# Decoder layer on one core: one part of the K split done by TensorE, and the expert stage in tiles of 128 slots

## What was changed

K's split: ScalarE reads K's bank once for the first bf16 part; TensorE then adds minus the identity times that part (plus the bias in it) into the same bank, as a bf16 product of 512 columns; ScalarE reads the bank a second time into `K32` (new item `k`), and the bank stays taken until that read. GpSimd's first subtraction of `S` goes. The stage strings, those of the first steps, and the places of the self-attention's items are laid out anew.

The expert stage: tiles of 128 slots (35 in place of 21). All experts' matrices are loaded once, from steps 30 and 31 on, in three transfers. The gathered rows are now the held operand and the weights the moving one, so the hidden values come out by row, and are turned by four transposes a tile, which VectorE copies out. Lists of slots, gathers and results have more buffers. The shapes of the tables that find a tile's expert follow.

The K split and the stage strings:

```diff
...
-SLOT = 256
+SLOT = 128
 REGION = 2048
 TILES = (2 * T + E * (SLOT - 1)) // SLOT
 ROW, DEST, WEIGHT, COLS = 0, 1, 2, 4
 NOWHERE = 2 * T + 512
-WB, YB, XB = 3, 4, 4
+YB, XB, TB = 6, 8, 4
+MOST = (T + SLOT - 1) // SLOT
+LISTS = [range(0, 1), range(1, 2), range(2, 4)] + [range(j, min(j + 4, TILES)) for j in range(4, TILES, 4)]
+LIST_OF = [k for k, tiles in enumerate(LISTS) for _ in tiles]
...
 BASE = [
-    "b E V0 +",
-    "m m V1 T0 O",
-    "m m V2 T1",
-    "m m K0 T2 A",
-    "m m K1 P0_0 S0",
-    "m m K2 P0_1 S1",
-    "m m P1_0 P0_2",
-    "m m S2 P1_1",
-    "m m M1 P1_2",
-    "m m R1 D",
-    "m m",
-    "m m",
+    "b E V0",
+    "m m T0 O",
+    "m m V1",
+    "m m K0 A",
+    "k0 m m T1 P0_0 + S0",
+    "m m V2 P1_0",
+    "m m T2 K1",
+    "k1 m m P0_1 + S1",
+    "m m M1 K2",
+    "k2 m m R1 P1_1 P0_2",
+    "m m + S2",
+    "m m P1_2 D",
     "m m N"]
 BASE_FIRST = [
-    "M0 E V0 R0 V1 V2 T0 O T1 T2 A + K0 B",
-    "m m K1 P0_0",
-    "m m K2 S0 P0_1 P0_2",
...
                     n, g = w + 2, i[0]
                     cols = slice(g * GW, (g + 1) * GW)
 
-                    pool.wait_ge(k_ready, n * G + g + 1)
-                    chain(nc.gpsimd.tensor_tensor(K32[:, cols], K32[:, cols], kpart[:, 0, cols], ALU.subtract))
+                    pool.wait_ge(rest_ready, n * G + g + 1)
...
-                    nc.scalar.activation(K32[:, cols], src, ACT.Identity, bias=bias[:, 1:2])
+                    held[g] = 5 + k
                     nc.scalar.activation(kpart[:, 0, cols], src, ACT.Identity, bias=bias[:, 1:2]
                                          ).then_inc(k_ready, 1)
+                elif kind == "k":
+                    n, g = w + 2, i[0]
+
+                    act.wait_ge(rest_mm, n * G + g + 1)
+                    nc.scalar.activation(K32[:, g * GW:(g + 1) * GW], PS[:, held[g], :], ACT.Identity, bias=bias[:, 1:2]
+                                         ).then_inc(rest_ready, 1)
                 elif kind == "V":
...
                                             ctxT[:, g * GT:(g + 1) * GT, :].rearrange("d k p -> d (k p)"),
-                                            start=True, stop=True)
+                                            start=True, stop=False, skip_group_check=True)
+                    held[i[0]] = 5 + k
                 elif kind == "V":
                     if i[0] == 0:
                         pe.wait_ge(ctxT_ready, (w + 2) * G)
@@ -1115,6 +1129,15 @@
                             scores(w, 1)
                         elif kind == "N":
                             scores(w + 1, 0)
+                        elif kind == "k":
+                            n, g = w + 2, i[0]
+                            if n == 0 and g == 0:
+
+                                pe.wait_ge(minus_made, 1)
+
+                            pe.wait_ge(k_ready, n * G + g + 1)
+                            nc.tensor.matmul(PS[:, held[g], 0:GW], minus16[:], kpart[:, 0, g * GW:(g + 1) * GW],
+                                             start=False, stop=True, skip_group_check=True).then_inc(rest_mm, 1)
                         elif kind == "W" and i[0] == 0:
                             pe.wait_ge(wsum_in, 1)
                             nc.tensor.matmul(PS[:, 0, 0:4], ones[:], wsum[:], start=True, stop=True).then_inc(wsum_done, 1)
...
```

The weights' loading, and TensorE's part of the expert stage:

```diff
...
                     sp.dma_start(g1[:, 0:n], scr_rows[:, t0:t0 + n, :]).then_inc(cx_in, 16)
+                elif kind == "XW":
+                    if i[0] == 0:
+
+                        sp.wait_ge(scores_ready, (B - 2) * KT)
+                        sp.dma_start(wd[:], w_down.rearrange("e (f p) d -> p (e f) d", p=FP)).then_inc(wd_in, 16)
+                    elif i[0] == 1:
+
+                        sp.wait_ge(scores_ready, (B - 1) * KT)
+                        sp.dma_start(wg[:], w_gate.rearrange("e d f -> d e f")).then_inc(wg_in, 16)
+                    else:
+
+                        for g in range(G):
+                            sp.wait_ge(kst_in[(B - 1) % KB][g], ((B - 1) // KB + 1) * 16 * CMB)
+                        sp.dma_start(wu[:], w_up.rearrange("e d f -> d e f")).then_inc(wu_in, 16)
...
                 row = sp.value_load(table[0:1, 0, j:j + 1], min_val=0, max_val=(E + 1) * REGION - SLOT)
-                sp.dma_start(listed[:, j], scr_slot[bass.ds(row, SLOT)].rearrange("(p h) c -> p h c", h=2)
-                             ).then_inc(list_in[j], 16)
-
-            def load_expert(j):
-                wb = j % WB
-                if j >= WB:
-
-                    sp.wait_ge(down_mm, j - WB + 1)
-                e = sp.value_load(table[0:1, 1, j:j + 1], min_val=0, max_val=E - 1)
-                sp.dma_start(wg[:, wb], w_gate[bass.ds(e, 1)].rearrange("e d f -> (e d) f")).then_inc(ew_in[wb], 16)
-                sp.dma_start(wu[:, wb], w_up[bass.ds(e, 1)].rearrange("e d f -> (e d) f")).then_inc(ew_in[wb], 16)
...
+
+            def gate(j, e):
+                if j == 0:
+                    pe.wait_ge(wg_in, 16)
+                pe.wait_ge(xsT_ready, j + 1)
+                if j >= 2:
+
+                    pe.wait_ge(silu_ready, j - 1)
+                nc.tensor.matmul(PS[:, j % 2, 0:F], xsT[:, j % TB, :], wg[:, bass.ds(e, 1), :].rearrange("d e f -> d (e f)"),
+                                 start=True, stop=True).then_inc(g_mm, 1)
+
+            def up(j, e):
+                if j == 0:
+                    pe.wait_ge(wu_in, 16)
+                if j >= 2:
+
+                    pe.wait_ge(h_ready, j - 1)
+                nc.tensor.matmul(PS[:, 2 + j % 2, 0:F], xsT[:, j % TB, :], wu[:, bass.ds(e, 1), :].rearrange("d e f -> d (e f)"),
+                                 start=True, stop=True).then_inc(u_mm, 1)
+
+            def turn_hidden(j):
+                pe.wait_ge(h_ready, j + 1)
                 if j >= 1:
 
-                    pe.wait_ge(h_ready, 2 * (j - 1) + half + 1)
-                for w, at, done in ((wg, 2 * half, g_mm), (wu, 2 * half + 1, gu_mm)):
-                    for q in range(2):
-                        f = 2 * half + q
-                        last = nc.tensor.matmul(PS[0:FP, at, q * SLOT:(q + 1) * SLOT], w[:, j % WB, f * FP:(f + 1) * FP],
-                                                xsT[:, j % 2, :], start=True, stop=True)
-                    last.then_inc(done, 1)
-
-            def down(j):
-                pe.wait_ge(h_ready, 2 * (j + 1))
+                    pe.wait_ge(hT_ready, j)
+                for f in range(FT):
+                    last = nc.tensor.transpose(PS[0:FP, 5, f * SLOT:(f + 1) * SLOT], hs[:, j % 2, f * FP:(f + 1) * FP], I32[:])
+                last.then_inc(h_mm, 1)
+
+            def down(j, e):
+                if j == 0:
+                    pe.wait_ge(wd_in, 16)
+                pe.wait_ge(hT_ready, j + 1)
                 if j >= 2:
 
-                    pe.wait_ge(y_ready, 2 * (j - 1))
-                for h in range(2):
-                    for f in range(FT):
-                        last = nc.tensor.matmul(PS[:, 5 + j % 2, h * D:(h + 1) * D], hT[:, j % 2, f, h * 128:(h + 1) * 128],
-                                                wd[:, j % WB, f, :], start=(f == 0), stop=(f == FT - 1))
+                    pe.wait_ge(y_ready, j - 1)
+                for f in range(FT):
+                    last = nc.tensor.matmul(PS[:, 6 + j % 2, 0:D], hT[:, j % 2, f, :],
+                                            wd[:, bass.ds(e, 1), f, :].rearrange("p e d -> p (e d)"),
+                                            start=(f == 0), stop=(f == FT - 1))
                 last.then_inc(down_mm, 1)
 
+            pe.wait_ge(table_ready, 1)
+            expert = [expert_of(0)]
             turn_slots(0)
+            turn_slots(1)
             for j in range(TILES):
-                gate_up(j, 0)
+                gate(j, expert[j])
+                if j >= 1:
+                    turn_hidden(j - 1)
+                up(j, expert[j])
                 if j + 1 < TILES:
-                    turn_slots(j + 1)
-                gate_up(j, 1)
+                    expert.append(expert_of(j + 1))
+                if j + 2 < TILES:
+                    turn_slots(j + 2)
                 if j >= 1:
-                    down(j - 1)
-            down(TILES - 1)
+                    down(j - 1, expert[j - 1])
+            turn_hidden(TILES - 1)
+            down(TILES - 1, expert[TILES - 1])
...
```

VectorE's part of it, with the buffer waits left out:

```diff
...
 
+            def hidden(j):
...
+                v.tensor_tensor(hs[:, j % 2, :], sg[:, j % 2, :], PS[:, 2 + j % 2, 0:F], ALU.mult).then_inc(h_ready, 1)
...
+                v.tensor_copy(hT[:, j % 2].rearrange("p f s -> p (f s)"), PS[0:FP, 5, :]).then_inc(hT_ready, 1)
...
```

More of the change, by code:

```diff
@@ L121 @@
 BASE_TURN = [
[L122 to L124 removed]
+    "M0 E V0 R0 V1 V2 T0 O T1 T2 A + K0 k0 B",
+    "m m m m K1 k1 P0_0",
+    "m m m m K2 k2 S0 P0_1 P0_2",
     "m m m m P1_0 S1",
@@ L137 @@
 CHAIN = {
[8 rows of a table removed]
[8 rows of a table added]
 CHAIN_3 = {
```

(133 more changed lines are left out.)

56 lines of the change are left out of this document (23 added, 33 removed), and 31 rows, old and new, of tables (CHAIN, EXTRA, FIRST).

## The program it belongs to

```python
x = x + _L0_attn_ref(_layernorm(x, axis=-1), wq, wk, wv, wo)      # quantised self-attention, 16 heads of 8
x = x + _L0_xattn_ref(_layernorm(x, axis=-1), ctx_1024, mask, Wq, bq, Wkv, bkv, Wo, bo)
x = x + _L0_ffn_ref(_layernorm(x, axis=-1), router_w, w_gate, w_up, w_down)

# cross-attention: Q 56 rows, K and V 1500 rows of each of 32 batch entries
attn = jnp.einsum('bhqd,bhkd->bhqk', Q, K) * scale
attn = jnp.where(key_padding_mask[:, None, None, :], -jnp.inf, attn)
attn = jax.nn.softmax(attn, axis=-1)
out = jnp.einsum('bhqk,bhkd->bhqd', attn, V)

# experts: T = 1792 rows, 8 experts of width 448, the best two for each row
for e in range(E):
    h = jax.nn.silu(x @ w_gate[e]) * (x @ w_up[e])
    out = out + combine[:, e:e + 1] * (h @ w_down[e])
```

## The kernel as it stood

| | before |
|---|---|
| median of three executions | 1352.08 us |
| the profiled execution | 1346.21 us, span 1344.4 us |
| mean granted TensorE clock | 0.868 of full |
| PE (TensorE products) busy | 1001.4 us, 74% |
| DVE (VectorE) | 809.5 us, 60% |
| ACT (ScalarE) | 649.1 us, 48% |
| POOL (GpSimd) | 657.4 us, 49% |
| 500 to 800 us: PE, DVE, ACT, POOL busy | 238.4, 210.5, 165.2, 151.7 us; clock 0.91 |
| 1160 to 1200 us: PE busy | 18.0 us; clock 0.71 |

### Its profile

One profiled execution on the slowest core, in us unless ns is written; L12 is line 12 of the kernel. 1 busy time (PEld: TensorE's weight loads), 2 busy tenths in 40 slices (PEclk: granted clock), 3 DMA queues, 4 the chain that ended last, 5 costly groups with the idle time before them and its releaser, 6 DMA issues.

```text
span 1344.4 us, 38751 instructions
## 1 busy us (share of the span) xinstructions
PE 1001.4 (74%) x16211; PEld 620.4 (46%) x16211; DVE 809.5 (60%) x1697; ACT 649.1 (48%) x1007; POOL 657.4 (49%) x664
## 2 busy tenths in 40 slices
PE   2345878888778887887788778878778987369883
PEld 1213544444444454544444444444445555258673
DVE  3666657877667766776767677757757565312222
ACT  3304534565546554655565556556555565123331
POOL 2766434646444644464446445645542650345552
PEclk9657777898879888898898989889999898679997
DMA  8432323333433343334333334344434320144554
GB/s 154 126 99 65 80 68 100 99 102 97 109 97 102 98 115 97 102 97 109 97 107 102 106 97 121 94 111 126 125 92 122 92 67 20 32 107 136 139 139 106
DMA packets 167328, 136.14 MB, mean 101 GB/s; under 512 B 58706, under 2 KB 161458, under 8 KB 167154
## 3 DMA queue, kind: packets, MB, share of 16 engines
q1 hardware_dynamic: 158930, 128.51, 35.1%
q0 software_dynamic: 3712, 4.66, 1.7%
q10 hardware_dynamic: 4512, 0.49, 0.4%
HBM read 47.81 MB, written 5.96 MB: 40 GB/s over the span
## 4 chain that ended last, share of the span: by engine, by line
PE 38%; DVE 18%; POOL 11%; DMA 10%; issue 9%; SPq 6%; ACT 6%; ACTq 2%; POOLq 0%; DVEq 0%
PE PS L970 8%; DVE mthird L1459 8%; PE PS L1003 6%; PE PS L1029 5%; PE PS L1010 5%; PE PS L953 4%; SPq L547 3%; DMA Kst<-kpart 3%; PE PS L994 3%; DMA Qs<-shift 2%; DMA xs<-scr_norm,listed 2%; ACT kpart L824 2%; POOL K L703 2%; PE PS L1157 2%; ACT probs L801 2%
## 5 line engine op out<-in xcount | busy, mean ns | idle before, releaser
L1459 DVE TENSOR_REDUCE mthird<-PS 120x1 f32<-120x500 f32 x768 | 481.0, 672 | 267.9 <-PE PS L1029 265.1
L801 ACT ACTIVATE probs<-PS 125x896 f32<-125x896 f32 x384 | 347.9, 922 | 198.4 <-PE PS L953 100.1
L1029 PE MATMUL PS<-Kst,Qs 62*56 62x500 bf16 x1536 | 210.6, 444 | 103.0 <-DMA Kst<-kpart 57.3
L970 PE MATMUL PS<-probs,V 125*17 125x112 f32 x6144 | 253.0, 289 | 37.4 <-ACT probs L801 37.0
L703 POOL TENSOR_TENSOR K<-K,kpart 128x512 f32<-128x512 f32 x96 | 112.0, 1167 | 343.4 <-ACT kpart L824 343.4
L970 PEld LDWEIGHTS PS<-probs,V 125*17 125x17 f32 x6144 | 139.4, 104 | 153.1 <-ACT probs L801 100.7
L953 PE MATMUL PS<-Qs,Kst 64*128 64x56 bf16 x6144 | 158.0, 192 | 4.7 <-DMA Qs<-shift 4.6
L953 PEld LDWEIGHTS PS<-Qs,Kst 64*128 64x128 bf16 x6144 | 113.4, 98 | 91.3 <-issue 75.7
L1029 PEld LDWEIGHTS PS<-Kst,Qs 62*56 62x56 bf16 x1536 | 53.8, 103 | 164.2 <-DVE mthird L1459 77.4
L1010 PE MATMUL PS<-Wv,ctxT 128*125 128x128 f32 x768 | 116.8, 301 | 9.0 <-ACT V L833 8.9
L833 ACT COPY V<-PS 125x512 f32<-125x512 f32 x96 | 56.2, 587 | 129.4 <-PE PS L1010 129.4
(11 more groups left out here) (208 smaller groups left out, 1106.8 us busy)
## 6 DMA issues: line engine op xcount, KB each, us to landing
Kst<-kpart SPq DMA_DIRECT2D x576, 128.0 KB, 2.5
cbuf<-ctx SPq DMA_DIRECT2D x32, 750.0 KB
wg<-w_gate SPq DMA_DIRECT2D x21, 224.0 KB, 2.7
wu<-w_up SPq DMA_DIRECT2D x21, 224.0 KB, 3.3
wd<-w_down SPq DMA_DIRECT2D x21, 224.0 KB, 3.9
Qs<-qpart SPq DMA_DIRECT2D x42, 56.0 KB, 2.0
Kst<-ones SPq DMA_DIRECT2D x6, 384.0 KB
back<-scr_pair SPq DMA_DIRECT2D x8, 224.0 KB, 3.5
```

The lines of the kernel that those rows point to most:

```text
L801: nc.scalar.activation(probs[:, kt % 2], PS[0:KP, 2 * (kt % 2):2 * (kt % 2) + 2, 0:4 * PC], ACT.Exp, scale=SCALE).then_inc(probs_ready, 1)
L970: last = nc.tensor.matmul(PS[32 * c:32 * c + VC, 4, r * PC:(r + 1) * PC], V[:, b % 2, kt, j, :], pr[:, j * PC:(j + 1) * PC], start=(kt == ...
L1029: last = nc.tensor.matmul(bk[a * SIDE:a * SIDE + S, 0:GK].rearrange("q (k p) -> q k p", p=KP), Qs[side, c % 2, j, at:at + S], Kst[side, n ...
L1459: v.tensor_reduce(mthird[:, u, g:g + 1], bk[0:MP, 0:GK], AX.X, ALU.max).then_inc(max_taken, 1)
```

## Measured

New time over old: 0.9636, so faster.

The kernel after took 1298.18 us (median of four, 1296.45 to 1302.21) beside 1347.3 us of the kernel before on the same chips: ratio 0.9636, 95% interval 0.9578 to 0.9695, so some 49 us less. The prediction was 1325 us. The profiled execution has a span of 1294.6 us where it had 1344.4 us, and a mean granted clock of 0.902 where it had 0.868.

What follows compares the result with a forecast made beforehand. TensorE was taken as the fullest engine, though waiting for a ring bank or `Kst` in the steps, and as pacing the expert tiles. Steps 7 + 24 - 2 - 3 = 26 us, 1352 to 1326 us; predicted 1325 us, range 1280 to 1362.

Steps and rivals of the forecast that it cites:

- The layout of the steps: In the steps: new stage strings spread the ring's units and give late K parts room; 20 of 103 us waited by maxima's products.
- 18 us of TensorE: In the steps: the new bf16 product, 0.25 us times 96, is 24 us, of which perhaps 18 us lie on the path.
- 10 us of held bank: In the steps: K's bank stays held over the stage border until ScalarE's second read; 10 us added.
- 15 us from GpSimd: In some steps: up to three GpSimd subtractions of 1.17 us leave the chain the maxima wait for; some 15 us saved.
- the strongest way to the slower side: In the steps: held bank stalls TensorE and VectorE 0.7 us beyond the sum per group, 67 us; slower by over 1%: 0.12.
- The first tile: Expert stage start: with weights already on chip, only list, gather and transposes remain, about 12 us, so 24 us go.
- the loads beside the last steps: Last steps: transfers of 5.5 MB of weights beside them may cost 3 us.
- The tile phase: Expert stage: TensorE sets the pace; 21 tiles are 122 us before, 35 tiles 124 us after, so nothing is gained.

## Looking back

### Why the prediction was wrong on the size, and partly right for other reasons

The change made the kernel 49 us faster (ratio 0.9636, 0.9578 to 0.9695), where 26 us were forecast. The main cause of the outcome: the new places of the self-attention's items in the steps, which alone gave 50 us on top of the new expert stage (ratio 0.9771 to 0.9399), and the new expert stage, which alone gave 31 us. The new main strings and the product into K's bank took 16 us each back. In order, from the old kernel: expert stage -31, layout -34 (places -50, strings back in +16; alone without the places the strings gave 3 us or nothing), product +16, together -49 us. Each of these is known to about 10 us either way; the traces, one for each kernel, show 35, 4 and 13 us between the first and the last of the 32 steps for the places, the strings and the product.

**The layout of the steps: 20 us were given to it, for room around the late K parts and an evener ring; it gave 34 us, and not through what I had named.** This is the step that failed. I had read the wait that stands first in the page, TensorE's maxima behind the transfer of K's parts (57 of 103 us idle), as what could be won. With the new main strings alone, that wait fell from 54.0 to 18.8 us and the time stayed (1314.3 beside 1314.6 us): 30 us of waiting for VectorE to free a ring bank stood in its place. So relieving that wait by itself was worth nothing. The new places alone cut it too, to 29.5 us, with no new wait before K's products, and there the time fell by 50 us. The self-attention's items I had not costed at all, though the trace of the kernel before shows what they do. VectorE from 644 us on, and GpSimd beside it, then TensorE:

```profile
647.91 1.25 DVE L1459 TENSOR_REDUCE mthird<-PS 120x1 f32<-120x500 f32 x2
649.20 0.38 DVE L1464 TENSOR_REDUCE mrow<-mthird 56x8 f32<-56x24 f32 x2
649.61 1.94 DVE L1255 TENSOR_TENSOR ra<-ra 112x2 f32<-112x2 f32 x1
651.59 2.25 DVE L1256 TENSOR_SCALAR ra<-ra 112x2 f32<-112x2 f32 x1
```

```profile
646.11 1.16 POOL L703 TENSOR_TENSOR K<-K,kpart 128x512 f32<-128x512 f32 x1
...
649.20 4.62 POOL L469 TENSOR_TENSOR prod<-qkv 112x1024 f32<-112x1024 f32 x2
```

```profile
650.37 0.38 PE L953 MATMUL PS<-Qs,Kst 64*128 64x56 bf16 x16
654.89 0.62 PE L1029 MATMUL PS<-Kst,Qs 62*56 62x500 bf16 x2 [4.14 <-DVE mthird L1459]
```

Two operations on two elements a partition, 0.15 us each at their shortest in the same trace, take 1.94 and 2.25 us while GpSimd runs two products over 1,024 elements. No maxima can be taken meanwhile, TensorE idles 4.14 us, and the shift that the next entry's scores need is late. The Trainium skill ("SBUF — State Buffer", Who interferes with whom) says that a VectorE operation with two SBUF inputs (against a GpSimd one that reads SBUF), or in a 2-port mode, shares a pair of ports with GpSimd and is blocked for the whole of a GpSimd instruction that came first. The two long rows agree: they end at 651.55 and 653.84 us, as GpSimd's two products do, the second at 653.82 us. No run here takes GpSimd's instruction away to prove it, and no trace shows the mode of the second operation, which has one tensor input.

That these stretched operations alone are worth 50 us is not shown. In the kernel with the new expert stage alone such a pair of some 4.2 us starts at 383.7, 517.5, 646.3 and 781.2 us, in the seventh, eleventh, fifteenth and nineteenth of the 31 spacings between the steps' outputs, the very ones that the new places shorten by 22 us. But one run speaks against them as the whole cause. Their whole busy time (two lines, nine times each):

```profile
L1306 DVE TENSOR_SCALAR ra<-ra 112x2 f32<-112x2 f32 (+1 forms) x9 | 10.8, 1195 | 0.3
...
L1305 DVE TENSOR_TENSOR ra<-ra 112x2 f32<-112x2 f32 (+1 forms) x9 | 9.5, 1058 | 0.5 <-POOL ra L727 0.2
```

```profile
L1305 DVE TENSOR_TENSOR ra<-ra 112x2 f32<-112x2 f32 (+1 forms) x9 | 4.0, 442 | 0.5 <-POOL ra L727 0.2
...
L1306 DVE TENSOR_SCALAR ra<-ra 112x2 f32<-112x2 f32 (+1 forms) x9 | 1.5, 166 | 0.3
```

The first pair is the expert stage alone, 20.3 us; the second has the new main strings as well, 5.5 us; with the new places instead it is 3.0 us. So with the strings they are short too, and the same four spacings are 18 us shorter, yet others grow by nearly as much and in all nothing is won. What the new places have beyond that is the spread of the self-attention's reductions (1.2 us each on VectorE) and GpSimd products over the four steps of a round. Which item carries it stays open; it was not tried item by item. The granted clock is no rival for the whole: between 200 and 1060 us it is 0.89 with the stage alone, 0.91 with the places, 0.92 with strings and places, and 0.94 in the kernel after, so the fastest kernel doesn't have the highest. What its rise from 0.89 to 0.91 adds to the 50 us was not separated.

**The product's cost: 18 us of TensorE and 10 us of held bank against 15 us from GpSimd, net +13 us; measured +16 us.** The net was near, but by luck: by the best estimates the parts were off and made up for each other. Reading K's bank late, with no product, cost 24 us (ratio 0.9519 to 0.9695); that run also made GpSimd's subtraction start later, so it is not the held bank alone. One more product cost 9 us. From the held bank without a product to the kernel after, which adds the product and takes GpSimd's subtraction off, the ratio falls by 0.0059, 8 us (intervals overlap); with 9 us for a product that would leave some 17 us as the worth of the shorter chain of K's parts. It lies near the 15 us that I gave it, but both of its terms are within their intervals of nothing, so it is an estimate and not shown. How the bank is held shows in the kernel after, ScalarE and TensorE:

```profile
715.54 0.69 ACT L832 ACTIVATE kpart<-PS,bias 128x512 bf16<-128x512 f32 x1 [1.21 <-PE PS L1016]
...
716.72 0.91 ACT L803 ACTIVATE probs<-PS 125x896 f32<-125x896 f32 x1
717.51 0.69 ACT L838 ACTIVATE K<-PS,bias 128x512 f32<-128x512 f32 x1
```

```profile
716.50 0.39 PE L1139 MATMUL PS<-kpart,minus 128*128 128x512 bf16 x1
716.82 0.40 PE L1043 MATMUL PS<-Kst,Qs 62*56 62x500 bf16 x2
718.26 0.40 PE L1043 MATMUL PS<-Kst,Qs 62*56 62x500 bf16 x2 [1.05 <-ACT K L838]
```

The product itself is over by 716.9 us. ScalarE first does the exponentials that stand before `k`, then reads K until 718.2 us, and the second pair of maxima, whose turn it is for that bank of three, starts at 718.26 us. I had put this at 0.1 us a group (10 us over 96); 24 us are 0.25 us a group. It is the path that I named as the strongest way to the slower side: 0.15 us a group beyond my sum, where I had feared 0.7 us.

**The first tile: 24 us were to go, 28 went.** The gap from the slots' write to the first gate product fell from 36 to 7.8 us. With the weights loaded all at once behind the first lists the kernel was 23 us slower. My 3 us for the loads beside the last steps don't show: the slots were written at 1150.7 us with them and at 1151.3 us without, in one trace each.

**The tile phase: +2 us expected, 5 us won.** I had said that TensorE sets the pace before and after, and priced all its columns alike: 5.8 us for an old tile of 256 slots, 3.5 us for a new one of 128 (at one price the 1,792 more columns are 3 us, not 2). Both halves were off. First, TensorE did not always set the pace before: from the first gate product to the last result's transfer it was busy for 105.2 of 121.8 us, and it waited for gathered rows. In the kernel after it is busy for 113.9 of 116.6 us and never waits for them there. Of the kernel before, from 1160 to 1344 us, the 14.0 us being the wait for the first tile:

```profile
PE PS L1144 <- DMA xs<-scr_norm,listed: 25.7, 11, 14.0
```

The other 11.7 us are twice what was won. An old tile that waits for nothing takes 5.46 us (1221.30 to 1226.76 us), 115 us for 21; that my price gave the old span of 122 us was luck. Second, columns of transposes are cheaper than those of products. In the timeline of the kernel after four transposes into 128 columns hold TensorE for 0.44 us until the next product starts, and four fp32 products of 128 columns, two instructions each, for 0.99 us (1201.60 to 1202.59 us), so a new tile takes 3.22 us.

```profile
1200.12 0.60 PE L1196 MATMUL PS<-I,hs 128*112 128x128 f32 x4
...
1200.56 0.92 PE L1187 MATMUL PS<-wu,xsT 128*128 x2
...
1201.60 1.15 PE L1207 MATMUL PS<-wd,hT 112*128 x8
```

So of the 23 us that the forecast fell short, 14 are the layout, 12 the expert stage (19 expected, 31 measured), and the product was 3 us dearer. The direction held because the layout, the first tile and the product had the right sign; the layout, sized from the wrong wait, missed by most.

### What to carry to other kernels

In a software pipeline where four engines pass work through a small ring, the wait at the head of the page may say where the lag comes out, not where it comes in: relieving it moved 35 us of waiting, most of it to another line, and no time. Look for short operations that last ten times their usual length, and for what a long GpSimd instruction stands beside, and try other places for a periodic side job early: they gave 50 us here, though which item did it stays open. Work that moves to TensorE isn't paid in its columns alone: if its result is accumulated in a bank that a ring needs, the late second read of that bank can cost more (24 us here) than the product (9 us). Weights that fit can be loaded before the stage that needs them (23 us).

### What the runs showed of the hardware that I had not expected

A VectorE operation on two fp32 elements a partition took from 0.154 us up to 1.949 us (L1255) and from 0.153 to 2.255 us (L1256) in the kernel before, the long ones beside GpSimd products of 2.3 us each. The three transfers of weights (1,792 KB each) beside the last two steps, 9 to 14 us each, did not delay the end of the steps measurably, and `wd` issued behind the other two landed after 21 us. Per column, fp32 transposes held TensorE for half as long as fp32 products of 128 columns: 0.44 us beside 0.99 us for four of each.
